# Reordering the first chunk of a fused sequence-block kernel on one core

## The chip, the cores and the metric

The kernel runs on one core of one Trainium2 chip. The metric is the device time of one execution in microseconds, the median of several runs. The engines are called PE (TensorE, matmuls and transposes), DVE (VectorE), ACT (ScalarE), POOL (GpSimd) and SP (SyncE, which only issues DMAs here).

## What is computed

Two stages follow each other on `x` of shape (2, 2048, 1024), both with a residual:

```
x = x + block(layernorm(x))              # block: below, model width 128, 4 layers
x = x + layernorm(x) @ w.T               # w = (nibbles - 8) * scales + w_ortho, 1024 x 1024

def block(x):
    h = x @ Win.T + bin                  # 1024 -> 128
    for each of 4 layers:
        y = silu(layernorm(h, ln1))
        h = h + scl * sconv(y)           # complex exponential filter along the sequence
        y = silu(layernorm(h, ln2) @ W1.T + b1)      # 128 -> 512
        h = h + y @ W2.T + b2                        # 512 -> 128
    return layernorm(h, lnl) @ Wout.T + bout         # 128 -> 1024
```

`sconv` is a first-order recurrence along the sequence with a complex factor p. The kernel splits p into modulus and direction: `y` is turned by a table of powers of the direction (`turn`), a real scan with the modulus (`decay`) runs over 512 positions for the real and the imaginary part, and the result is turned back.

## The kernel before, in words

The sequence is cut into 4 chunks of 512 positions, and there are 2 batch rows (streams). A chunk has 8 stages, stage m being layer m // 2 % 4 of stream m % 2, and 8 token tiles of 128 rows. All engines walk through the same numbered slots (`for n in SLOTS`, -4 to 42), each with its own hand-written order, and meet only at semaphores. Slot n holds, where they exist:

- the mixing of stage n (`mixer_of`): normalise (index 0), `y`, rotation, scans, turning back, additions into `h`
- the MLP of stage n - 1 (`mlp_of`): normalise (index 1), `yn_hi` and `yn_lo`, W1 in three passes of rounded pieces, `ff`, W2, addition into `h`
- the front of one token tile: its layernorm, transposes and the Win product (`fronts_of`, `win_of`)
- the preparation of one 128-row block of `w` (`weight_of`, slots 1 to 8): nibbles unpacked, scaled, `w_ortho` added, transposed, split into `w_hi` and `w_lo`
- from slot 9 on, the last layernorm's product with Wout and the middle layernorm of a tile (`middle_of`), from slot 10 on the big 1024x1024 product of a tile (`big`, L1097 to L1099)

Slots 1 to 9 are those for which `filling(n)` is true: there is no big product yet to fill PE. Stage n + 1 works on the other stream, so the mixing of slot n + 1 needs the MLP's result that slot n adds (L901), and the MLP of slot n + 1 needs the mixing of slot n (L1037, L1040, semaphore `mixed`). PE transposes `h` to tokens for both at the end of a slot (L1077), first for the MLP, which waits for `mixed`.

Steps that the change and the prediction touch, each engine in its own order inside a slot:

- DVE: statistics for index 0 (`stats`, L862 to L867), those of the front tile (`stats_w`, L847 to L854), `yn_lo` (L959), `w_lo` of the previous block (`weight_lo`, L909), unpacking (L992, L993), rotation (L1011), scans (L1018), the copy of the last column `z_last` (L1027), turning back (L1029), the last two additions of mixing (L1037, L1040), the addition of the MLP (`add_mlp`, L901), statistics for index 1.
- ACT: normalise 1 (L577), `yn_hi` (L666), `yn` (L672), the Win result `h_in` (L614), normalise 0 (L577), `y` (L648), `ff` (L695) with the front's `xT` (L588) between, the scaling of the unpacked weights (L702), at the slot's end `w_hi` (L734).
- POOL: `root` 0 (L443 and L445: reciprocal root of the variance by a power, and its product with the mean), `root_w` of the front tile (L426, L430), the doubling of `turn` for a coming layer (`double_table`, L504 to L510; two levels in odd slots up to 5, the last and largest in even slots up to 6), the addition of `w_ortho` (L548), `carry` of the state for the next chunk (L453 to L458), root 1, `bias` (L438).
- PE: MLP features (L1084), half of Win (L1144), W1's first two column blocks (L1217, L1218), the mixer's features (L1084), the third passes (L1225), the front's transposes (L1091), W2 (L1235) with the other two blocks of W1 between, tokens (L1077), transposes of `w` (L1091).

The first mixing of each layer (slots 2, 4 and 6) may not rotate before the doubling of its table is done:

```
if 0 < l and m < STAGES_PER_CHUNK and st == 0:
    dve.wait_ge(table_step, TABLE_STEPS * (LEVELS - SHARED_LEVELS) * l)
```

## Time and profile before

| | us |
|---|---|
| median of 3 runs | 920.68 (920.31 to 921.03) |
| the profiled execution | 924.39 |
| its span | 922.6 |
| PE busy | 842.0 (91%) |
| PE loading weights | 637.8 (69%) |
| DVE busy | 605.2 (66%) |
| ACT busy | 439.3 (48%) |
| POOL busy | 359.9 (39%) |

The profile is one execution, taken by the hardware profiler. An engine's busy time is the time with one of its instructions running; the span runs from the first to the last instruction, and the execution's own time is what was measured around it. The mean granted clock of PE was 0.963 of full speed. In what follows a slot n begins when the last mixing addition (L1040) of slot n - 1 ends; slots 3, 4 and 5 begin at 103.30, 123.25 and 142.64 us of the span.

### The profile page before, as it was taken

The page shows a single profiled execution, that of the slowest core. Times are in us where ns is not written, and L with a number is a line of the kernel's source. Part 1 is how long each engine was busy: PE and PEld are TensorE (multiplying, and loading weights), DVE is VectorE, ACT ScalarE, POOL GpSimd, SP SyncE. Part 2 cuts the span into 40 slices and gives each one's busy share as a digit, 9 for nine tenths or more (in the row PEclk, how much of TensorE's full clock was granted, in tenths as well). Part 3 has the DMA queues.
Part 4 walks back from the last instruction along what each step waited for, and adds up shares of the span by engine and source line. Part 5 has one row for each costly group of instructions (what it writes and reads, how often), then busy time and mean ns, then how long its engine had stood idle before and what let it go on. Part 6 is the DMA issues. An engine that isn't in the chain of part 4 may idle for free.

```text
span 922.6 us, 11595 instructions
## 1 busy us (share of the span) xinstructions
PE 842.0 (91%) x3826; PEld 637.8 (69%) x3826; DVE 605.2 (66%) x1257; ACT 439.3 (48%) x777; POOL 359.9 (39%) x534
## 2 busy tenths in 40 slices
PE   4777777777899999999999999999999999999998
PEld 4565454555577777787777777777777777788886
DVE  6757788777867676778767675756666666334442
ACT  4655665566745454546455555545444443322111
POOL 4546667655534343434434343422222222222210
PEclk9779797888999999999999999999999999999999
DMA  7222121121102111112112111111111111121211
GB/s 275 92 69 80 57 81 58 57 90 60 45 23 73 66 69 69 68 69 70 46 69 70 69 69 46 47 46 39 50 50 47 46 46 46 47 77 61 92 69 46
DMA packets 18705, 61.07 MB, mean 66 GB/s; under 512 B 1939, under 2 KB 3030, under 8 KB 18646
## 3 DMA queue, kind: packets, MB, share of 16 engines
q1 hardware_dynamic: 18596, 60.32, 18.7%
q8 instruction: 31, 0.51, 0.2%
q14 instruction: 28, 0.23, 0.1%
q10 hardware_dynamic: 50, 0.01, 0.0%
HBM read 43.55 MB, written 16.78 MB: 65 GB/s over the span
## 4 chain that ended last, share of the span: by engine, by line
PE 79%; DVE 8%; ACT 8%; issue 4%; POOL 0%; DMA 0%; ACTq 0%; POOLq 0%
PE bank L1097 14%; PE bank L1099 14%; PE bank L1098 14%; PE bank L1235 9%; PE bank L1144 7%; PE bank L1091 5%; PE bank L1084 4%; PE bank L1077 4%; PE bank L1217 3%; ACT normed L577 3%; PE bank L1218 3%; PE bank L1225 2%; DVE z_last L1027 2%; DVE z L1018 1%; DVE z L1011 1%
## 5 line engine op out<-in xcount | busy, mean ns | idle before, releaser
L1097 PE MATMUL bank<-w_hi,x_hi 128*128 128x512 f32 x512 | 210.5, 411 | 1.0 <-DVE x_lo L924 1.0
L1098 PE MATMUL bank<-w_lo,x_hi 128*128 128x512 f32 x512 | 202.2, 395 | 0.0
L1099 PE MATMUL bank<-w_hi,x_lo 128*128 128x512 f32 x512 | 202.2, 395 | 0.0
L695 ACT ACTIVATE ff<-bank,par 128x512 f32<-128x512 f32 x128 | 84.4, 686 | 158.3 <-PE bank L1225 158.3
L443 POOL TENSOR_TENSOR rstd<-var,minus_half 128x4 f32<-128x4 f32 x72 | 76.9, 1068 | 204.6 <-DVE var L867 204.5
L874 DVE TENSOR_TENSOR xr<-bank,xr 128x512 f32<-128x512 f32 x128 | 86.4, 689 | 92.8 <-PE bank L1099 92.8
L426 POOL TENSOR_TENSOR rstd_w<-var_w,minus_half 128x1 f32<-128x1 f32 x64 | 48.5, 758 | 239.7 <-DVE var_w L854 238.2
L1235 PE MATMUL bank<-ff,W2T 128*128 128x512 f32 x256 | 128.8, 602 | 5.9 <-ACT ff L695 5.8
L862 DVE BATCH_NORM_STATS2 bn<-bank 128x6 f32<-128x256 f32 x144 | 54.6, 420 | 92.0 <-PE bank L1077 91.5
L1099 PEld LDWEIGHTS bank<-w_hi,x_lo 128*128 128x128 f32 x512 | 96.1, 188 | 23.7
L577 ACT ACTIVATE normed<-bank,shift,rstd 128x128 f32<-128x128 f32 x288 | 108.2, 466 | 7.1 <-POOL shift L445 7.1
L1097 PEld LDWEIGHTS bank<-w_hi,x_hi 128*128 128x128 f32 x512 | 96.2, 188 | 20.9 <-DVE x_lo L924 1.2
L1098 PEld LDWEIGHTS bank<-w_lo,x_hi 128*128 128x128 f32 x512 | 96.4, 188 | 19.8
L1217 PE MATMUL bank<-yn_hi,W_hi 128*128 128x512 f32 x128 | 79.7, 623 | 3.5 <-ACT yn_hi L666 3.5
L1018 DVE TENSOR_TENSOR_SCAN z<-decay,state,z 128x512 f32<-128x512 f32 x64 | 78.5, 1268 | 0.0
L438 POOL TENSOR_TENSOR xr<-xr,bout_rows 128x1024 f32<-128x1024 f32 x32 | 76.4, 2388 | 0.0
L1144 PE MATMUL bank<-xT,WinT 128*128 128x256 f32 x256 | 68.3, 424 | 7.0 <-ACT xT L588 4.0
L568 ACT ACTIVATE z<-xr,shift_w,rstd_w 128x1024 f32<-128x1024 f32 x32 | 39.5, 1233 | 71.7 <-POOL shift_w L430 71.0
L1084 PE MATMUL bank<-ident,normed 128*128 128x128 f32 x288 | 47.8, 293 | 25.9 <-ACT normed L577 25.6
L1144 PEld LDWEIGHTS bank<-xT,WinT 128*128 128x128 f32 x256 | 54.5, 217 | 17.1 <-issue 8.1
L1235 PEld LDWEIGHTS bank<-ff,W2T 128*128 128x128 f32 x256 | 43.5, 190 | 32.4 <-issue 14.5
L924 DVE TENSOR_TENSOR x_lo<-bank,x_hi 128x512 fp32r<-128x512 f32 x64 | 41.2, 686 | 37.2 <-ACT x_hi L728 37.2
(134 smaller groups left out, 1355.0 us busy)
## 6 DMA issues: line engine op xcount, KB each, us to landing
xr<-in_L_attn_x_dram SPq DMA_DIRECT2D x36, 512.0 KB, 4.1
out_dram<-xr SPq DMA_DIRECT2D x32, 512.0 KB, 2.9
xin<-in_L_attn_x_dram SPq DMA_DIRECT2D x26, 512.0 KB, 3.3
xr<-in_L_ffn_w_ortho_dram SPq DMA_DIRECT2D x8, 512.0 KB, 3.3
xr<-n_L_ffn_base_packed_dram SPq DMA_DIRECT2D x8, 256.0 KB, 3.6
xr<-in_L_attn_W_dram SPq DMA_DIRECT2D x1, 1024.0 KB, 5.1
z<-in_L_attn_Win_dram SPq DMA_DIRECT2D x1, 512.0 KB, 8.2
normed<-in_L_attn_Wout_dram SPq DMA_DIRECT2D x1, 512.0 KB, 6.4
```

The source lines that it names most:

```text
L443: nc.gpsimd.tensor_tensor(rstd[:, i, :], var[:, i, :], minus_half[:, :], ALU.pow).then_inc(rstd_ready[i], 1)
L577: last = nc.scalar.activation(normed[:, lane, r, :], bank[b][:, r * P:(r + 1) * P], ACT.Identity, bias=shift[:, i, r:r + 1], scale=rstd[:, ...
L695: nc.scalar.activation(ff[:, j % 2, :], bank[b][:, :], ACT.Silu, bias=col("b1", layer(c) * FT + j)).then_inc(drained[b], 1)
L874: vv.tensor_tensor(at, bank[b][:, :], at, ALU.add).then_inc(drained[b], 1)
L1018: scans.append(step(vv.tensor_tensor_scan(z[:, part, :], decay[:, l:l + 1].to_broadcast([P, CHUNK]), z[:, part, :], state[:, l, st, part:p ...
L1084: last = tr(ps[:, r * P:(r + 1) * P], normed[:, lane, r, :], ident[:, :])
L1097: mm(ps, hi, w_h, start=first, stop=False)
L1098: mm(ps, hi, w_l, start=False, stop=False)
L1099: return mm(ps, lo, w_h, start=False, stop=last)
L1144: last = mm(bank[b][:, 0:2 * P], WinT[:, q, :], xT[:, q, :], start=(q == 0), stop=(q == K - 1))
L1217: mm(ps[:, :], W1_hi[:, layer(c), at], yn_hi[:, :], start=True, stop=False)
L1235: mm(bank[b][:, :], W2T[:, layer(c), j, :], ff[:, j % 2, :], start=(j == 0), stop=(j == FT - 1)).then_inc(ff_used if j < FT - 1 else fille ...
```

## The change

The change touches the orders inside a slot alone; the same values are computed. Five things move:

- POOL: the addition of `w_ortho` (now `add_ortho`) goes, for blocks 1 to 7, from behind the doubling to right behind root 0. Root 1 goes ahead of `carry`, in all slots.
- ACT: in slots 1 to 9 normalise 0 comes right behind normalise 1, ahead of `yn_hi`; `y` comes ahead of the Win result; the scaling of unpacked weights is gone.
- DVE: it does that scaling itself as a third instruction behind the two of unpacking (`unpack`), for blocks 1 to 7 right behind the statistics for index 0, with `weight_lo` of the previous block behind it, both ahead of the front's statistics.
- DVE: in slots 1 to 9 the MLP's addition comes ahead of the last two additions of mixing.
- PE: in slots 1 to 9 the transposes of the mixer's features come behind the Win matmuls, ahead of W1 (in slot 9 ahead of Wout too).

```
 POOL
                 if m is not None:
                     root(0, m)
+                if w is not None and w > 0:
+                    add_ortho(w)
 ...
-                if w is not None:
-                    pool.wait_ge(deq_ready, w + 1)
-                    pool.wait_ge(w_loaded[w % 2], 32 * (w // 2 + 1))
-                    nc.gpsimd.tensor_tensor(w_nat[w % 2], w_deq, w_nat[w % 2], ALU.add).then_inc(w_ready, 1)
+                if w == 0:
+                    add_ortho(w)
+                if mlp_of(n + 1) is not None:
+                    root(1, mlp_of(n + 1))
                 if m is not None and m + STAGES_PER_CHUNK < STAGES:
                     carry(m)
-                if mlp_of(n + 1) is not None:
-                    root(1, mlp_of(n + 1))
 ACT
                     normalise(1, c, n)
+                    if filling(n) and m is not None:
+                        normalise(0, m, n)
 ...
+                if m is not None:
+                    if c is None or not filling(n):
+                        normalise(0, m, n)
+                    mixer_input(m)
                 if filling(n) and win_of(n) is not None:
                     win_out(win_of(n))
-                if m is not None:
-                    normalise(0, m, n)
-                    mixer_input(m)
 ...
-                        if j == 1 and w is not None:
-                            act.wait_ge(offsets_ready, w + 1)
-                            nc.scalar.activation(w_deq, offsets.rearrange("p i two -> p (i two)"), ACT.Identity,
-                                                 bias=minus_8_scales[:, w:w + 1],
-                                                 scale=col("scales", w)).then_inc(deq_ready, 1)
 DVE
+            def unpack(w):
+                dve.wait_ge(w_loaded[w % 2], 32 * (w // 2 + 1))
+                nib = nibbles_in[w % 2]
+                if w > 0:
+                    dve.wait_ge(w_ready, w)
+                vv.tensor_scalar(offsets[:, :, 0], nib, 15, None, ALU.bitwise_and).then_inc(offsets_ready, 1)
+                vv.tensor_scalar(offsets[:, :, 1], nib, 4, 15, ALU.logical_shift_right,
+                                 ALU.bitwise_and).then_inc(offsets_ready, 1)
+                if w == 0:
+                    dve.wait_ge(tables_shared, 1)
+                dve.wait_ge(offsets_ready, 2 * (w + 1))
+                vv.tensor_scalar(w_deq, offsets.rearrange("p i two -> p (i two)"), col("scales", w),
+                                 minus_8_scales[:, w:w + 1], ALU.mult, ALU.add).then_inc(deq_ready, 1)
 ...
                 if filling(n):
+                    if w is not None and w > 0:
+                        unpack(w)
+                    before = weight_of(n - 1)
+                    if before is not None and mid is None and n > 1:
+                        weight_lo(before)
                     for f in fr[:1]:
                         front_stats(f)
 ...
                     settle(back[0])
+                    if filling(n):
+                        add_mlp(c)
                     step(vv.scalar_tensor_tensor(h[:, st, :], z[:, 0, :], col("scl", l), src[:, st, :],
                                                  ALU.mult, ALU.add))
 ...
-                if filling(n):
-                    add_mlp(c)
 PE
                 if filling(n) and win_of(n) is not None:
                     win(win_of(n), KH, K)
+                if m is not None and filling(n):
+                    to_features(("mixer features", m), 0, ("mixer tokens", m))
 ...
                         if 0 in pieces:
-                            if m is not None and filling(n):
-                                to_features(("mixer features", m), 0, ("mixer tokens", m))
                             pe.wait_ge(yn_lo_ready, c + 1)
```

POOL's order from root 1 at the end of slot 3 to the carry of slot 4. The names are the program's: `rstd` and `shift` are what a root gives, `turned` and `state` the carry, `bout_rows` and `turn` the doubling, `xr` the addition of `w_ortho`. Before:

```order
L443 TENSOR_TENSOR rstd<-var,minus_half 128x4
L445 TENSOR_TENSOR shift<-negmean,rstd 128x4
L443 TENSOR_TENSOR rstd<-var,minus_half 128x4
L445 TENSOR_TENSOR shift<-negmean,rstd 128x4
L426 TENSOR_TENSOR rstd_w<-var_w,minus_half 128x1
L430 TENSOR_TENSOR shift_w<-negmean_w,rstd_w 128x1
L504 TENSOR_SCALAR bout_rows<-turn,power 128x512 x2
L508 TENSOR_TENSOR turn<-bout_rows 128x256
L510 TENSOR_TENSOR turn<-bout_rows 128x256
L548 TENSOR_TENSOR xr<-xr 128x1024
L453 TENSOR_SCALAR turned<-z_last,power 128x2 x2
```

With the change (root is still L443 and L445, the carry L453 to L458, the addition L465, the doubling L510 to L516):

```order
L443 TENSOR_TENSOR rstd<-var,minus_half 128x4
L445 TENSOR_TENSOR shift<-negmean,rstd 128x4
L453 TENSOR_SCALAR turned<-z_last,power 128x2 x2
L456 TENSOR_TENSOR state<-turned 128x1
L458 TENSOR_TENSOR state<-turned 128x1
L443 TENSOR_TENSOR rstd<-var,minus_half 128x4
L445 TENSOR_TENSOR shift<-negmean,rstd 128x4
L465 TENSOR_TENSOR xr<-xr 128x1024
L426 TENSOR_TENSOR rstd_w<-var_w,minus_half 128x1
L430 TENSOR_TENSOR shift_w<-negmean_w,rstd_w 128x1
L510 TENSOR_SCALAR bout_rows<-turn,power 128x512 x2
L514 TENSOR_TENSOR turn<-bout_rows 128x256
```

The carry now stands between the two roots, and the addition of 1,024 columns between root 0 and the doubling.

DVE in slot 4, from the statistics for index 0 (L862) to the addition of the MLP (L901). Before:

```order
L862 BN_STATS bn<-bank 128x6 x2
L866 TENSOR_SCALAR negmean<-bn 128x4
L867 TENSOR_SCALAR var<-bn 128x4
L847 BN_STATS bn_w<-xin 128x6 x2
...
L959 TENSOR_TENSOR yn_lo<-yn,yn_hi 128x512
L909 TENSOR_TENSOR w_lo<-bank,w_hi 128x4x128 x2
L992 TENSOR_SCALAR xr<-xr 128x512
L993 TENSOR_SCALAR xr<-xr 128x512
L1011 TENSOR_TENSOR z<-y,turn 128x512 x2
...
L1037 SCALAR_TENSOR_TENSOR h<-z,par,h 128x512
L1040 SCALAR_TENSOR_TENSOR h<-z,par,h 128x512
L901 SCALAR_TENSOR_TENSOR h<-bank,par,h 128x512
```

With the change:

```order
L865 BN_STATS bn<-bank 128x6 x2
L869 TENSOR_SCALAR negmean<-bn 128x4
L870 TENSOR_SCALAR var<-bn 128x4
L921 TENSOR_SCALAR xr<-xr 128x512
L922 TENSOR_SCALAR xr<-xr 128x512
L927 TENSOR_SCALAR xr<-xr,par,minus_scales 128x1024
L912 TENSOR_TENSOR w_lo<-bank,w_hi 128x4x128 x2
L850 BN_STATS bn_w<-xin 128x6 x2
...
L904 SCALAR_TENSOR_TENSOR h<-bank,par,h 128x512
L1052 SCALAR_TENSOR_TENSOR h<-z,par,h 128x512
L1055 SCALAR_TENSOR_TENSOR h<-z,par,h 128x512
```

Unpacking (L921, L922), with the scaling (L927) behind it, and `w_lo` now come ahead of the front's statistics; the MLP's addition (L904) comes first of the three additions.

PE in slot 9, where the first product with Wout is. Before:

```order
L1084 MATMUL bank<-ident,normed 128x128 x8
L1077 MATMUL bank<-ident,h 128x128 x4
L1097 MATMUL bank<-Wout_hi,fin_hi 128x512
...
L1099 MATMUL bank<-Wout_hi,fin_lo 128x512
L1217 MATMUL bank<-yn_hi,W_hi 128x512
L1218 MATMUL bank<-yn_hi,W_lo 128x512
...
L1084 MATMUL bank<-ident,normed 128x128 x4
L1225 MATMUL bank<-yn_lo,W_hi 128x512 x2
```

With the change:

```order
L1097 MATMUL bank<-ident,normed 128x128 x8
L1090 MATMUL bank<-ident,h 128x128 x4
L1097 MATMUL bank<-ident,normed 128x128 x4
L1110 MATMUL bank<-Wout_hi,fin_hi 128x512
...
L1112 MATMUL bank<-Wout_hi,fin_lo 128x512
L1232 MATMUL bank<-yn_hi,W_hi 128x512
```

The second transposes of `normed`, the mixer's features, stand ahead of the six Wout matmuls and of W1 now.

## Rows read from the trace of the kernel before

**Rows 1.** Busy time by stretch: us, then PE, PEld, DVE, ACT, POOL, clock, DMA

```profile
123.00:143.00 20.00, 14.92 (x70) 10.11 (x71) 16.73 (x30) 12.33 (x22) 14.14 (x17) 0.98 0.19 66
...
260.00:607.00 347.00, 346.55 (x1639) 266.74 (x1637) 241.56 (x499) 176.02 (x318) 139.38 (x184) 1.00 0.17 61
```

**Rows 2.** Chain of waits, slot 4: start us, us, what

```profile
126.83 1.16 ACT normed L577 x3
...
134.01 1.29 DVE z L1011 x2
...
137.71 2.17 DVE z_last L1027
```

**Rows 3.** Instructions of line L1027: ns min/median/max, first and last start

```profile
L1027 DVE COPY z_last<-z x24: 168/169/2155, 46.1 to 579.5; 128x2 f32<-128x2 f32 x24
```

**Rows 4.** Timeline of POOL, slot 4: start us, us, what, idle before

```profile
126.39 1.01 POOL L443 TENSOR_TENSOR rstd<-var,minus_half 128x4 f32<-128x4 f32 x1
...
132.42 1.01 POOL L510 TENSOR_TENSOR turn<-bout_rows 128x256 f32<-128x256 f32 x1
136.88 2.95 POOL L548 TENSOR_TENSOR xr<-xr 128x1024 f32<-128x1024 f32 x1 [3.44 <-issue]
```

**Rows 5.** Timeline of PE, after slots 3, 5 and 9

```profile
123.31 0.99 PE L1077 MATMUL bank<-ident,h 128*128 128x128 f32 x5 [2.67 <-DVE h L1040]
...
162.44 0.86 PE L1077 MATMUL bank<-ident,h 128*128 128x128 f32 x3 [1.79 <-DVE h L1040]
...
243.25 0.66 PE L1077 MATMUL bank<-ident,h 128*128 128x128 f32 x4 [0.88 <-DVE h L1040]
```

**Rows 6.** Timeline of DVE, slot 4

```profile
130.32 0.99 DVE L959 TENSOR_TENSOR yn_lo<-yn,yn_hi 128x512 fp32r<-128x512 f32 x1 [2.66 <-ACT yn_hi L666]
...
132.44 0.41 DVE L992 TENSOR_SCALAR xr<-xr 128x512 int32<-128x512 int32 x1
132.77 0.96 DVE L993 TENSOR_SCALAR xr<-xr 128x512 int32<-128x512 int32 x1
...
141.88 0.75 DVE L1040 SCALAR_TENSOR_TENSOR h<-z,par,h 128x512 f32<-128x512 f32 x1
142.55 0.75 DVE L901 SCALAR_TENSOR_TENSOR h<-bank,par,h 128x512 f32<-128x512 f32 x1
```

**Rows 7.** Timeline of POOL, slot 9

```profile
226.04 2.34 POOL L438 TENSOR_TENSOR xr<-xr,bout_rows 128x1024 f32<-128x1024 f32 x1
```

**Rows 8.** Timeline of POOL, slot 0: the carry's first two and its last

```profile
56.82 0.57 POOL L453 TENSOR_SCALAR turned<-z_last,power 128x2 f32<-128x2 f32 x2
...
57.62 0.19 POOL L458 TENSOR_TENSOR state<-turned 128x1 f32<-128x1 f32 x1
57.77 1.04 POOL L443 TENSOR_TENSOR rstd<-var,minus_half 128x4 f32<-128x4 f32 x1
```

**Rows 9.** Timeline of PE, slots 2 and 3

```profile
91.69 0.40 PE L1218 MATMUL bank<-yn_hi,W_lo 128*128 128x512 f32 x1
93.20 0.63 PE L1084 MATMUL bank<-ident,normed 128*128 128x128 f32 x4 [1.12 <-ACT normed L577]
...
110.53 0.79 PE L1217 MATMUL bank<-yn_hi,W_hi 128*128 128x512 f32 x1 [0.87 <-ACT yn_hi L666]
...
111.98 0.63 PE L1218 MATMUL bank<-yn_hi,W_lo 128*128 128x512 f32 x1
...
113.43 0.78 PE L1225 MATMUL bank<-yn_lo,W_hi 128*128 128x512 f32 x1
```

**Rows 10.** Timeline of POOL, slots 2 and 6: the doubling's last instruction

```profile
90.70 0.73 POOL L510 TENSOR_TENSOR turn<-bout_rows 128x256 f32<-128x256 f32 x1
...
171.98 0.72 POOL L510 TENSOR_TENSOR turn<-bout_rows 128x256 f32<-128x256 f32 x1
```

**Rows 11.** Chain of waits, slots 2 and 6: the rotation

```profile
94.68 1.29 DVE z L1011 x2
...
174.13 1.29 DVE z L1011 x2
```

**Rows 12.** Timeline of PE, slot 9: the first Wout matmul

```profile
231.19 0.77 PE L1097 MATMUL bank<-Wout_hi,fin_hi 128*128 128x512 f32 x1
```

More of the change, by code:

```diff
@@ L459, in carry, with add_ortho @@
                                         ALU.subtract).then_inc(state_ready, 1)
+            def add_ortho(w):
+                pool.wait_ge(deq_ready, w + 1)
+                pool.wait_ge(w_loaded[w % 2], 32 * (w // 2 + 1))
+                nc.gpsimd.tensor_tensor(w_nat[w % 2], w_deq, w_nat[w % 2], ALU.add).then_inc(w_ready, 1)
             power_steps = [0]
@@ L962, in _ @@
                     prep_lo(0)
-                before = weight_of(n - 1)
-                if before is not None and mid is None:
-                    weight_lo(before)
                 if mid is not None:
@@ L986, in _ @@
                                      ALU.mult).then_inc(tables_shared, 1)
-                if w is not None:
-                    dve.wait_ge(w_loaded[w % 2], 32 * (w // 2 + 1))
-                    nib = nibbles_in[w % 2]
-                    if w > 0:
-                        dve.wait_ge(w_ready, w)
-                    vv.tensor_scalar(offsets[:, :, 0], nib, 15, None, ALU.bitwise_and)
-                    vv.tensor_scalar(offsets[:, :, 1], nib, 4, 15, ALU.logical_shift_right,
-                                     ALU.bitwise_and).then_inc(offsets_ready, 1)
+                if w == 0:
+                    unpack(w)
                 if m is not None:
@@ L1045, in _ @@
                     prep_lo(-1)
-                if filling(n):
-                    add_mlp(c)
                 if mlp_of(n + 1) is not None:
                     stats(1, mlp_of(n + 1))
-                if c is not None and not filling(n):
+                if c is not None and (m is None or not filling(n)):
                     add_mlp(c)
```

## The prediction

> **What bounds the kernel now.** I read first the busy times by stretch: from 260 us on, TensorE (PE) is busy 346.55 of 347 us at full granted clock, while in the first chunk's slot 4 it is busy 14.92 of 20 us [rows 1]. Only the first chunk's slots, up to about 260 us, can give or take time; what the change does later lies beside a full PE. Next, the chain of waits in slot 4: one serial loop passes from one slot's mixing to the next, PE transposes, GpSimd's (POOL) roots, ScalarE's (ACT) normalising, PE, ACT's `y`, VectorE's (DVE) rotation, scans, the copy of `z_last`, and the additions into `h` [rows 2]. The copy holds that chain 2.17 us for 128x2 elements, against a median of 169 ns over all 24 copies [rows 2, 3]. The POOL timeline says why: `w_nat` is added there from 136.88 for 2.95 us, to 139.83, when the copy ends too [rows 2, 4]. Last, PE's idle time at the end of each slot, before the next one's first transposes: 2.67 after slot 3 (the seven slots 1 to 4 and 6 to 8 lie between 2.60 and 2.75), 1.79 after slot 5 and 0.88 after slot 9 [rows 5]. That gap is all that separates the end of the MLP's last matmul from the end of mixing. **It is the slack of the second chain**, W1, `ff`, W2: whatever shortens mixing alone wins at most part of it.
>
> **The change, part by part.**
>
> *ACT's dequantisation* leaves ACT (1.25 us a slot, beside idle time) and becomes a third DVE instruction after the two unpacking ones (0.41 us alone [rows 6]). A 128x512 float addition takes DVE 0.75 us [rows 6], so I bound the new 128x1024 one by 0.7 and 1.3 us. DVE does all this right after its statistics, where it idled 2.66 us [rows 6]. Cost on the path by itself: nothing, covered by that idle time; if the cover went, some 1.5 us a slot.
>
> *The addition of `w_ortho`* moves on POOL ahead of the front's root and of the table doubling, so it no longer meets the copy: mixing gets 2.17 - 0.17 = 2.0 us shorter in slots 1 to 8. In return everything behind it on POOL is later by its own length. The nearest row, the same shape on POOL, takes 2.34 us [rows 7].
>
> *The carry* moves from in front of root 1 (where POOL idled) to between root 1 and root 0. Unhindered its four instructions took 0.99 us, 56.82 to 57.81 [rows 8], and the next started 0.04 us before that end: 0.95 us.  Its new neighbour is the unpacking, and POOL and that stretch each other: 0.96 instead of 0.41 us at 132.77, beside the doubling [rows 4, 6]. I take 1.5 us between 0.95 and 1.9: the lower end is the clean row, the upper adds what three DVE instructions of 0.4 to 0.7 us could hold up. In slot 4 root 0, which started at 126.39 and takes 1.3 us with its product, would be done at 126.39 + 1.5 + 1.3 = 129.2, 5.9 us after the slot's start at 123.25. Slots that begin with PE at its 1.2 GHz level, where a pass of W1 takes 0.63 and not 0.40 us (slots 3 and 2 in [rows 9]), I put 0.4 us later for their transposes. I take 6.2 us for all, where normalise 1 ends at 127.99, 4.7 us in [rows 2].
>
> The Trainium skill (SBUF — State Buffer, Who interferes with whom) says that a DVE instruction in a 2-port mode and a POOL one exclude each other for a whole instruction. The copy that ends with POOL's addition agrees. By that rule the carry would stand at its upper end, and the sum would be 5.5 us.
>
> *ACT and PE*: normalise 0 now precedes `yn_hi`, and its features are transposed before W1. `y` gets some 1 to 2 us earlier, yet the MLP waits for normalise 0. In odd slots: 6.2 + 1.5 (normalise) + 0.9 (four transposes, 0.66 us at the 2.4 GHz level [rows 5]) + 1.9 (four W1 passes, 110.53 to 111.98 for three and 0.4 more) = 10.5 us, against L1225 at 113.43 - 103.30 = 10.13 now [rows 9]. W2 ends 0.4 us **later**. In even slots the transposes waited 1.12 us for normalise 0 behind the W1 passes (slot 2 in [rows 9]); that wait goes, and `yn_lo` is the next thing late, leaving 0.8 to 1.1 us.
>
> *The MLP's addition before the last two mixing additions*. If W2 is the last to end, 3 x 0.75 us of DVE work lie behind it [rows 6], 2.3 with what lies between, before PE may start the next slot. So a slot bound by the MLP changes by (W2's shift) + 2.3 - (its gap now):
> - slot 1: -0.5 + 2.3 - 2.6 = -0.8
> - slot 2: -1.1 + 2.3 - 2.7 = -1.5
> - slots 3, 5, 7: +0.4 + 2.3 less 2.7, 1.8, 2.7 = 0.0, +0.9, 0.0; I round the sum up to +1.2, PE being at 1.2 GHz for more of slot 5
> - slot 8: -0.8 + 2.3 - 2.7 = -1.2
>
> *Slots 4 and 6: the table.* The first rotation of layers 1 to 3 waits for POOL's doubling. It ended at 133.43 in slot 4 for a rotation at 134.01, and at 172.70 for 174.13 in slot 6 [rows 2, 4, 10, 11]. Carry (1.5) and addition (2.34) now stand before it, so rotation waits until about 137.0 and 176.5, 3.0 and 2.4 us later than now. The copy gives 2.0 back, the addition before the end takes 0.7: +1.7 and +1.1 us. In slot 2 the doubling ended at 91.43 for a rotation at 94.68, 3.3 us early [rows 10, 11], so it does not decide there.
>
> *Slot 9.* The bias addition (2.34 us) already stood before root 0 [rows 7]; the carry, 0.95 us here, joins it, and normalise 0 runs from about 231.0 to 232.5, ahead of `yn_hi`. Its transposes, now ahead of the Wout matmuls, hold those from 231.19 [rows 12] to about 233.3. W1 and DVE's work on Wout follow 2.1 us late; of that the transposes that no longer stand behind W1 give back 0.6 to 1.3 us, as PE's clock will have it. W2 ends 0.8 to 1.5 us later, the gap is only 0.88 us, so between 0.8 + 2.3 - 0.9 = +2.2 and +2.9: +2.6 us.
>
> Sum: -0.8 - 1.5 + 1.2 + 1.7 + 1.1 - 1.2 + 2.6 = **+3.1 us**. Against the profiled execution (924.39 us, of which the span is 922.6) that is 927.5; against the median of 920.68, which stands 3.7 us lower, **923.8 us**.
>
> **Rivals.** A difference of 0.2%, 1.84 us, is about what a measurement of this kernel can tell from none.
>
> *A, 50%: slower, as summed.* New waits (table, normalise 0 behind the carry, DVE's additions behind W2) eat what the copy gave. Its own range is +1.9 to +6 us, 922.6 to 926.7. A tenth of all, within these 50%, is that POOL and DVE exclude each other for whole instructions, so that the carry costs 1.9 us in slots 3 to 8: 6 x 0.4 = 2.4 more, 926.2 us. For it: the gaps above, which are far smaller than the 16 us that eight freed copies suggest.
>
> *B, 30%: faster.* One mechanism: the carry slips through between DVE's instructions at 0.95 us. Then slots 3 to 8 each gain 0.55 us on mine (6 x 0.55 = 3.3), PE idles less and is at 2.4 GHz through W1 in slots 3, 5, 7 and 9, where a pass takes 0.63 us at the slow level against 0.40 [rows 9], some 0.8 us for four: 3.1 - 3.3 - 3.2 = -3.4, or 917.3 us. It decides if root 0 is done before about 5.4 us of a slot. Against it: DVE's unpacking starts just when root 1's product and the carry want to run.
>
> *C, 20%: no change within 1.84 us.* The doubling is late by under 1 us in slots 4 and 6 and the rest cancels: about 920.7.
>
> That the copy stays blocked gets no chance of its own: in slots 2, 4, 6, 7 and 8 POOL has nothing long left to run by then, and in slots 3 and 5, where the doubling may still run, W2 ends last anyway.
>
> **The numbers.** Range 915.5 to 928.5: B's value and A's upper end, each with 1.8 us more, for which PE's clock can go either way, above all after slots 4 and 6, at whose ends it would idle some 4 us. Faster 0.30, same 0.20, slower 0.50.
>
> **What would show it.** Right: copies of `z_last` at 0.17 us throughout; DVE idle before L904 (the MLP's addition) on PE's W2 in slots 2, 3, 5, 7, 8; DVE idle before L1024 on POOL's table in slots 4 and 6, rotation near 14 us after the slot's start; normalise 0 waiting on POOL's shift; PE's gap before the slot's first transposes about 2.3 us; slot 9 above 22 us long. Wrong: root 0 ready with normalise 1's end, PE gaps under 2 us, slots of 18 us or less. Then W2 ends earlier than I have it, and the kernel is faster.

## The result, and the profile after

The changed kernel took **932.51 us** (931.61 to 933.9, 4 runs) against 920.49 us (920.1 to 921.03, 4 runs): a ratio of 1.0134, 95% interval 1.0119 to 1.0149. It is 12.0 us slower; the forecast was 3.1 us, and 932.5 lies above its range. The profiled execution took 931.61 us, its span is 929.8 us, PE's mean granted clock 0.956.

Busy time by stretch, slot 4 and the full stretch that answers to [rows 1] (us, then PE, PEld, DVE, ACT, POOL, clock, DMA):

```profile
122.40:144.10 21.70, 14.66 (x68) 9.68 (x68) 14.09 (x29) 11.22 (x21) 11.93 (x15) 0.93 0.18 61
267.00:614.00 347.00, 346.54 (x1639) 266.84 (x1637) 249.91 (x499) 176.07 (x317) 113.35 (x184) 1.00 0.18 61
```

PE has 14.7 us of work in slot 4, 14.9 before, in a slot that is 2.3 us longer. From 267 us on it is as full as it was, and what follows slot 9 takes 679.9 us for 679.4, so the loss lies in the first chunk. The chain of waits through slot 4, from the carry on (start us, us, what), answers to [rows 2] and [rows 4]:

```profile
125.83 0.96 POOL turned L453 x2
...
127.21 0.99 POOL rstd L443
...
128.43 2.35 POOL xr L465
...
131.57 3.59 POOL bout_rows L510 x2
135.16 0.07 issue
135.23 0.73 POOL turn L514
135.96 0.70 POOL turn L516
...
136.75 1.29 DVE z L1024 x2
...
140.46 0.18 DVE z_last L1040
```

Before, this chain ran through ACT's `y` to the rotation at 134.01, 10.76 us into the slot. Now it runs through POOL: carry, root 0, addition, doubling. The rotation starts 14.37 us into the slot, at the table's end. The copy of the last column is free in all 24 cases, against a maximum of 2,155 ns in [rows 3] (ns min/median/max, first and last start), but the line below it is new: a rotation instruction of 2,865 ns, where 694 was the longest before.

```profile
L1040 DVE COPY z_last<-z x24: 168/169/170, 45.7 to 586.7; 128x2 f32<-128x2 f32 x24
L1024 DVE TENSOR_TENSOR z<-y,turn x64: 678/684/2865, 42.0 to 769.5; 128x512 f32<-128x512 f32 x64
```

That instruction is in slot 1. DVE's timeline there (start us, us, what, idle before):

```profile
69.21 0.81 DVE L927 TENSOR_SCALAR xr<-xr,par,minus_scales 128x1024 f32<-128x1024 int32 x1
69.93 3.47 DVE L1024 TENSOR_TENSOR z<-y,turn 128x512 f32<-128x512 f32 x2
73.32 2.45 DVE L1031 TENSOR_TENSOR_SCAN z<-decay,state,z 128x512 f32<-128x512 f32 x2
75.81 0.17 DVE L1040 COPY z_last<-z 128x2 f32<-128x2 f32 x1
```

and POOL's:

```profile
70.15 2.70 POOL L465 TENSOR_TENSOR xr<-xr 128x1024 f32<-128x1024 f32 x1 [3.47 <-issue]
```

The scaling on DVE releases POOL's addition just as DVE begins the two rotations. They take 3.47 us instead of 1.29. What the copy gave back (2.15 - 0.17 us) the rotation takes.

The end of slot 7 shows the changed order of the additions on DVE:

```profile
205.34 0.75 DVE L904 SCALAR_TENSOR_TENSOR h<-bank,par,h 128x512 f32<-128x512 f32 x1 [2.49 <-PE bank L1248]
206.01 0.74 DVE L1052 SCALAR_TENSOR_TENSOR h<-z,par,h 128x512 f32<-128x512 f32 x1
206.79 0.75 DVE L1055 SCALAR_TENSOR_TENSOR h<-z,par,h 128x512 f32<-128x512 f32 x1
```

DVE idles 2.49 us with the mixing's result ready but for its last two additions, until W2 is done. PE's idle time ahead of the first transposes, after slots 3, 6, 7 and 9, answers to [rows 5]:

```profile
122.44 1.09 PE L1090 MATMUL bank<-ident,h 128*128 128x128 f32 x8 [2.46 <-DVE h L1055]
...
187.53 1.97 PE L1090 MATMUL bank<-ident,h 128*128 128x128 f32 x8 [5.30 <-DVE h L1055]
...
207.59 0.44 PE L1090 MATMUL bank<-ident,h 128*128 128x128 f32 x2 [2.46 <-DVE h L1055]
...
249.95 0.90 PE L1090 MATMUL bank<-ident,h 128*128 128x128 f32 x4 [2.53 <-DVE h L1055]
```

2.46 us where W2 ends last; 5.30 where the table does; 2.53 us after slot 9, where it was 0.88. Slot 9 on PE:

```profile
233.45 1.08 PE L1097 MATMUL bank<-ident,normed 128*128 128x128 f32 x4 [3.08 <-ACT normed L583]
...
236.52 1.09 PE L1097 MATMUL bank<-ident,normed 128*128 128x128 f32 x4 [1.14 <-ACT normed L583]
237.26 0.78 PE L1110 MATMUL bank<-Wout_hi,fin_hi 128*128 128x512 f32 x1
```

and DVE behind it:

```profile
240.18 0.69 DVE L877 TENSOR_TENSOR xr<-bank,xr 128x512 f32<-128x512 f32 x1 [0.49 <-PE bank L1112]
240.91 1.29 DVE L850 BATCH_NORM_STATS2 bn_w<-xr 128x6 f32<-128x512 f32 x2
...
242.60 1.29 DVE L1024 TENSOR_TENSOR z<-y,turn 128x512 f32<-128x512 f32 x2
```

The Wout matmuls begin 11.01 us into the slot, 8.28 before [rows 12]. DVE's work on their result stands in its queue ahead of the rotation, which starts 16.35 us into the slot instead of 13.64. Both chains end late here, within 0.4 us of each other: the turning back at 247.79 us and W2 at 247.42.

Slot by slot (us, from one mixing's end to the next). The second profile is e17's for the kernel before and e16's for the changed one (below). The forecast is that of the whole change:

| slot | before, two profiles | after, two profiles | difference | forecast |
|---|---|---|---|---|
| 1 | 29.71 / 26.52 | 30.80 / 27.96 | +1.1 / +1.4 | -0.8 |
| 2 | 24.54 / 24.56 | 23.47 / 23.54 | -1.1 / -1.0 | -1.5 |
| 3, 5, 7 | 59.67 / 59.76 | 60.84 / 62.65 | +1.2 / +2.9 | +1.2 |
| 4 | 19.38 / 19.98 | 21.68 / 22.13 | +2.3 / +2.2 | +1.7 |
| 6 | 20.37 / 19.39 | 22.14 / 21.68 | +1.8 / +2.3 | +1.1 |
| 8 | 20.20 / 20.19 | 18.71 / 19.21 | -1.5 / -1.0 | -1.2 |
| 9 | 20.28 / 20.28 | 23.65 / 23.61 | +3.4 / +3.3 | +2.6 |
| sum | | | +7.1 / +10.1 | +3.1 |

### The profile page after: what moved, and what is told of

The parts are those of the page before. It is cut to its first block, busy times and chain, and to the rows that moved or that the text cites. A ratio compares the mean times of both kernels' runs of the same rounds, so it can differ in the third digit from the quotient of the medians.

```text
span 929.8 us, 11601 instructions
## 1 busy us (share of the span) xinstructions
PE 839.7 (90%) x3826; PEld 638.3 (69%) x3826; DVE 607.6 (65%) x1265; ACT 431.9 (46%) x769; POOL 321.7 (35%) x534
## 3 DMA queue, kind: packets, MB, share of 16 engines
q1 hardware_dynamic: 18596, 60.32, 18.7%
## 4 chain that ended last, share of the span: by engine, by line
PE 77%; POOL 8%; DVE 6%; ACT 5%; issue 3%; DMA 0%; DVEq 0%; POOLq 0%; ACTq 0%
PE bank L1110 14%; PE bank L1112 14%; PE bank L1111 14%; PE bank L1248 10%; PE bank L1104 5%; PE bank L1157 4%; PE bank L1090 4%; PE bank L1097 3%; PE bank L1232 3%; PE bank L1233 3%; PE bank L1238 3%; ACT normed L583 2%; POOL rstd L443 2%; POOL bout_rows L510 1%; DVE z L1024 1%
## 5 line engine op out<-in xcount | busy, mean ns | idle before, releaser
L443 POOL TENSOR_TENSOR rstd<-var,minus_half 128x4 f32<-128x4 f32 x72 | 77.5, 1076 | 334.8 <-DVE var L870 334.8
L1157 PE MATMUL bank<-xT,WinT 128*128 128x256 f32 x256 | 65.8, 413 | 9.0 <-ACT par L626 5.0
L1090 PE MATMUL bank<-ident,h 128*128 128x128 f32 x256 | 44.4, 306 | 29.9 <-DVE h L1055 29.9
L1097 PEld LDWEIGHTS bank<-ident,normed 128*128 128x128 f32 x288 | 36.4, 149 | 44.4 <-issue 38.7
```

The costliest lines, as they stand in the source:

```text
L443: nc.gpsimd.tensor_tensor(rstd[:, i, :], var[:, i, :], minus_half[:, :], ALU.pow).then_inc(rstd_ready[i], 1)
L1090: last = tr(ps[:, r * P:(r + 1) * P], src[:, r * P:(r + 1) * P], ident[:, :])
L1097: last = tr(ps[:, r * P:(r + 1) * P], normed[:, lane, r, :], ident[:, :])
L1157: last = mm(bank[b][:, 0:2 * P], WinT[:, q, :], xT[:, q, :], start=(q == 0), stop=(q == K - 1))
```

## The experiments

Each kernel was timed against the kernel before on the same chip. Slots are those of its own profile. The medians come from several chips, on which the kernel before itself had 919.6 to 921.5 us. A difference between two medians below can therefore be off by some 2 us; where it matters, the difference by the ratios is given too. Profiles of one unchanged kernel differ by up to 0.6 us in the means of slots 3, 5, 7 and of slots 4, 6.

| kernel | median us | ratio, interval | slots 3, 5, 7 (mean) | 4, 6 (mean) | 9 |
|---|---|---|---|---|---|
| before | 920.49 | | 19.89 | 19.88 | 20.28 |
| after | 932.51 | 1.0134 [1.0119, 1.0149] | 20.28 | 21.91 | 23.65 |
| e1 carry back | 922.37 | 1.0006 [0.9991, 1.0021] | 19.46 | 20.57 | 21.58 |
| e2 MLP's addition back | 917.87 | 0.9952 [0.9932, 0.9971] | 17.36 | 21.32 | 22.94 |
| e3 POOL's addition back | 936.21 | 1.0155 [1.0131, 1.0179] | 20.98 | 22.31 | 23.45 |
| e4 e1 and e2 together | 909.92 | 0.9865 [0.9844, 0.9887] | 16.29 | 20.06 | 21.65 |
| e5 normalise 0 back | 929.26 | 1.0095 [1.0065, 1.0126] | 20.21 | 21.70 | 21.58 |
| e7 only the MLP's addition | 928.57 | 1.0076 [1.0049, 1.0104] | 20.30 | 20.42 | 19.91 |
| e8 e4, doubling first | 903.41 | 0.981 [0.9781, 0.9838] | 16.30 | 18.61 | 21.66 |
| e9 e8, slot 9 as it was | 901.03 | 0.9779 [0.9756, 0.9802] | 16.05 | 18.78 | 18.83 |
| e10 only the carry | 924.66 | 1.0041 [1.002, 1.0061] | 20.09 | 20.48 | 20.25 |
| e11 only the dequantisation | 910.66 | 0.9897 [0.9866, 0.9927] | 18.00 | 19.44 | 18.77 |
| e12 e9, addition later in slot 1 | 902.18 | 0.9803 [0.9773, 0.9834] | 16.28 | 18.57 | 19.17 |
| e14 only normalise 0 | 920.42 | 1.0007 [0.9991, 1.0022] | 19.94 | 19.63 | 20.72 |
| e15 e11, doubling first | 907.11 | 0.9867 [0.9834, 0.99] | 17.74 | 18.37 | 18.76 |

### The carry: e1 and e10

e1 is the changed kernel with root 1 behind the carry again; e10 is the kernel before with root 1 ahead of it.

```
 POOL, e1 (e10 the other way round)
-                if mlp_of(n + 1) is not None:
-                    root(1, mlp_of(n + 1))
                 if m is not None and m + STAGES_PER_CHUNK < STAGES:
                     carry(m)
+                if mlp_of(n + 1) is not None:
+                    root(1, mlp_of(n + 1))
```

> The changed kernel (932.5 us) with one thing undone: POOL's carry stands ahead of root 1 again. Its profile has root 0 start 4.8 to 5.2 us after a slot's start, where it could start at 3.1 to 3.5. Theory P (root 0 behind the carry holds normalise 0, and through it yn_hi, W1 and W2, and the table): about 1.0 us less in slots 3, 5, 7, 8 each, 1.7 in slots 4 and 6, 1.0 to 1.5 in slot 9: 8 to 9 us in all, 924. Theory Q (the carry is off the path, the loss is the MLP's addition ahead of mixing's last two and POOL's addition): no more than 1 us, 931 to 933.

> The kernel before (about 921 us) with one thing of the change alone: root 1 ahead of the carry on POOL. There normalise 0 runs some 4 us after root 0 is ready, so a root 0 that is 1 to 1.7 us later reaches nobody: within 1 us of the kernel before. Rival: the carry alone costs what undoing it gave in e1_carry_back, 10 us, or a good part of it through the later doubling in slots 4 and 6 (it ended 0.6 and 1.4 us ahead of rotation): +1 to +3 us from that.

The carry's place costs the changed kernel 932.5 - 922.4 = 10.1 us (11.8 by the ratios), and the kernel before 3.8 us (the difference of 0.41%), where at most 1 us had been expected. POOL in slot 4 of e1, which begins at 121.86:

```profile
123.73 1.23 POOL L443 TENSOR_TENSOR rstd<-var,minus_half 128x4 f32<-128x4 f32 x1 [4.09 <-DVE var L870]
...
125.26 1.00 POOL L443 TENSOR_TENSOR rstd<-var,minus_half 128x4 f32<-128x4 f32 x1
```

Root 0 starts 3.40 us into slot 4 with the carry back, 4.78 in the changed kernel and 3.14 in the kernel before. So the carry between the two roots accounts for 1.38 of the 1.64 us. The other 0.26 us is there without it: root 1 takes longer beside DVE's early unpacking (its first instruction 1.23 us here and 1.16 in the changed kernel, 1.04 before). In the changed kernel the delay reaches the ends of slots 2 and 4 to 9, which are 0.7 to 2.1 us shorter in e1, as either the table or W2 hangs on root 0. In the kernel before the carry sets root 0 back by 0.98 us against root 1 in slots 3 to 6; slots 3, 5 and 7 lengthen by 0.2 us on average and 4 and 6 by 0.6, no more than two profiles of one kernel differ.

### The order of the additions: e2 and e7

```
 DVE, e2 (e7 the other way round, in the kernel before)
-                    if filling(n):
-                        add_mlp(c)
                     step(vv.scalar_tensor_tensor(h[:, st, :], z[:, 0, :], ...
 ...
+                if filling(n):
+                    add_mlp(c)
                 if mlp_of(n + 1) is not None:
                     stats(1, mlp_of(n + 1))
```

> The changed kernel with one thing undone: the MLP's addition stands behind mixing's last two additions again. Theory Q: in slots 3, 5, 7, 8 (and 2 in part) DVE waits for W2 with mixing's last two additions behind it, so 2.2 us come off each of those; 0.7 us off slots 4, 6 and 9, which the mixing chain sets: 10 to 13 us in all, 920 to 922. Theory P alone: slots are set by what comes before W2, and only 0.7 us a slot come off, some 6 us, 926.

> The kernel before (920.9 us) with one thing of the change alone: the MLP's addition ahead of mixing's last two. There W2 ended 2.6 us before mixing, so DVE has not to wait for it; mixing's end moves by the addition's own 0.67 us in slots 1 to 8 and by some 1.4 us in slot 9: +6 to +7 us, 927. Rival: the tokens of the next mixing start that much earlier and give it back, so no more than +1 us.

This is the dearest part: 14.6 us in the changed kernel (16.8 by the ratios). PE's timeline at the end of slot 3 of e2, behind the last four W2 matmuls:

```profile
117.25 2.06 PE L1248 MATMUL bank<-ff,W2T 128*128 128x512 f32 x4
119.15 0.60 PE L1090 MATMUL bank<-ident,h 128*128 128x128 f32 x4
120.16 0.66 PE L1090 MATMUL bank<-ident,h 128*128 128x128 f32 x4 [0.41 <-DVE h L904]
```

With the mixing's additions first, its result is ready when W2 ends: PE goes on with the transposes for the next MLP at once and idles 0.41 us for the others, where the changed kernel idles 2.46 us. The slots 3, 5 and 7 are 2.9 us shorter on average than in the changed kernel, while 4 and 6, which hang on the table, give 0.6. Alone in the kernel before, the edit costs 7.0 us by the ratio (0.76%). Its profile shows only 0.5 us more on average in slots 3 to 7 and 1.0 us less in slot 2, and was itself 2.7 us under its median. Where the rest of the 7.0 us lies stays open.

### Both undone: e4

Both edits above, in the changed kernel.

> Both undone, carry and MLP's addition. If P and Q are two separate losses they add up: 932.5 - 8.5 - 11 = 913, below the kernel before (920.5). If both remove the same wait, it stays near the better of the two, 920.

909.9 us, below both kernels. What is left of the change is worth 10.6 us, and the two edits together cost 22.6 us, somewhat less than the two taken one by one from the whole (10.1 + 14.6 = 24.7; by the ratios 24.8 against 28.5). **Two moves of a few instructions turn a gain of 1.35% into a loss of 1.34%.**

### The dequantisation: e11 and e3

e11 is the kernel before with this part alone: unpacking, scaling and `w_lo` early on DVE, the addition early on POOL. e3 is the changed kernel with only POOL's addition behind the doubling again.

```
 POOL, e3
-                if w is not None and w > 0:
-                    add_ortho(w)
 ...
-                if w == 0:
+                if w is not None:
                     add_ortho(w)
```

> The kernel before with the dequantisation's part of the change alone: unpacking, scaling and w_lo early on DVE, POOL's addition of w_ortho early. Copies of z_last at 0.17 us, 2 us less mixing in slots 3, 5, 7, 8, of which W2 lets through about 1.9 (1.2 in slot 5); the doubling 2.3 us later, so slots 4 and 6 gain 0 to 1; slot 1 nothing, since the addition blocks the second rotation. 913 to 915. Rival: the addition and unpacking cost POOL and DVE as much elsewhere as they free, 919 to 922.

> The changed kernel with one thing undone: POOL adds w_ortho behind the table doubling again in slots 2 to 6 (the unpacking and scaling stay early on DVE). If the table is what slots 4 and 6 wait for: rotation there comes 2.3 us earlier, 4 to 5 us in all, 928. If something else holds rotation there: the same 932, and DVE idles before rotation in slots 4 and 6 on ACT's y.

The whole gain is in this part: -9.8 us. But the place of the addition matters as much as its being early. In e3 it starts beside DVE's chain, in slot 3 beside the turning back:

```profile
119.03 3.67 DVE L1040 TENSOR_TENSOR z<-z,turn 128x512 f32<-128x512 f32 x2
```

with POOL's

```profile
119.46 2.69 POOL L465 TENSOR_TENSOR xr<-xr 128x1024 f32<-128x1024 f32 x1
```

and in slots 1, 2, 4, 6 and 8 beside the rotation (3.47 to 3.49 us). So the expected gain of 4 to 5 us did not come. The rotation in slot 4 does start earlier, 12.80 us into the slot for 14.37, but takes 3.49 us for 1.29, the slot is 0.6 us longer, and e3 is 3.7 us slower than the changed kernel. Right behind root 0, as in the changed kernel, it stands beside `w_lo` in slot 2 and the front's statistics in slots 2 to 8, which keep their 1.27 us for two.

### Slot 1: e12

e9 with one wait on POOL: the addition of block 0 starts when both rotations of slot 1 are done.

```
                 if w == 0:
+                    pool.wait_ge(y_rotated, 2 * m + 2)
                     add_ortho(w)
```

> e9_and_slot_9_back (901.0 us), where in slot 1 POOL's addition of w_ortho waits until both rotations have been done. In all runs with the scaling on DVE the second rotation of slot 1 ended with that addition (3.47 us for the two instead of 1.29). Theory: it is held by the addition, so the two take 1.3 us here. If the scans, which read two operands in SBUF too, let the addition run beside them, 2.2 us come off slot 1, 899; if they hold it, it blocks the copy of z_last by about 2 us again as it did before the change, and nothing comes off, 901.

DVE in slot 1:

```profile
69.52 1.29 DVE L1029 TENSOR_TENSOR z<-y,turn 128x512 f32<-128x512 f32 x2
70.73 4.53 DVE L1036 TENSOR_TENSOR_SCAN z<-decay,state,z 128x512 f32<-128x512 f32 x2
```

and POOL:

```profile
70.94 3.23 POOL L465 TENSOR_TENSOR xr<-xr 128x1024 f32<-128x1024 f32 x1 [4.67 <-DVE z L1029]
```

The rotation is back at 1.29 us and the scans take 4.53 instead of 2.45. Rotation, scans and copy together are 1.29 + 2.45 + 2.15 = 5.89 us in the kernel before, 3.47 + 2.45 + 0.17 = 6.09 in the changed one and 1.29 + 4.53 + 0.17 = 5.99 here. POOL's addition costs this chain 2.0 to 2.2 us **wherever** it meets it in slot 1; a wait only chooses where. The time is that of e9 within the intervals.

### Normalise 0 and the features: e5, e14, e15

e5 takes the move out of the changed kernel; e14 has it alone, in the kernel before. e15 is e11 with the doubling ahead of the front's root in slots 2 to 6 (the diff at e8).

```
 ACT, e14
                     normalise(1, c, n)
+                    if filling(n) and m is not None:
+                        normalise(0, m, n)
 PE
+                if m is not None and filling(n):
+                    to_features(("mixer features", m), 0, ("mixer tokens", m))
```

> The changed kernel (932.5 us) with one thing undone: normalise 0 and the transposes of the mixer's features stand behind yn and W1's first passes again, in slots 1 to 9. If moving them delays W1 behind root 0 (my step on normalise 0): W2 ends 0.3 to 0.7 us earlier in slots 3, 5 and 7, 0.7 later in slot 8, rotation and Wout in slot 9 come 2 us earlier: 3 us in all, 929 to 930. If the earlier y was worth something: slower, 934 or more.

> The kernel before with one edit alone: the normalisation of root 0 right behind that of root 1, the mixer's features ahead of W1's matmuls (in slot 9 ahead of Wout's), y ahead of win_out; all else in its old place. Theory 'the second scan starts earlier': with the MLP's result still the last addition, each slot gains only where W2 has slack to the mixing, so 0.3 to 0.9 us a slot and 914 to 918 us in all. Theory 'W1 waits behind the features': W2 ends later by the features' time, so the MLP ends the slots and the time is 920 to 925 us. Slot 9 alone: up to 2 us longer, since Wout's matmuls come behind.

> The dequantisation part alone (910.7 us) with the doubling ahead of the front's root in slots 2 to 6. If the table ends slots 2, 4 and 6 there: each 1.0 to 1.4 us shorter and slots 3 and 5 unchanged, 907 us. If normalise 0's move is worth something only once the table is early, this stays 4 to 6 us above the 901.0 us of the kernel that has both. If that move is worth nothing even then, 901 to 903 us.

Alone it is worth nothing (920.42 against 919.8 us). ACT's `y` in slot 3 of e14:

```profile
108.07 0.78 ACT L648 ACTIVATE y<-bank,par 128x512 f32<-128x512 f32 x1
```

and DVE:

```profile
108.84 1.28 DVE L912 TENSOR_TENSOR w_lo<-bank,w_hi 128x512 fp32r<-128x512 f32 x2
110.04 0.51 DVE L995 TENSOR_SCALAR xr<-xr 128x512 int32<-128x512 int32 x1
110.46 0.67 DVE L996 TENSOR_SCALAR xr<-xr 128x512 int32<-128x512 int32 x1
111.06 1.28 DVE L1014 TENSOR_TENSOR z<-y,turn 128x512 f32<-128x512 f32 x2
112.26 4.52 DVE L1021 TENSOR_TENSOR_SCAN z<-decay,state,z 128x512 f32<-128x512 f32 x2
```

`y` is done at 108.85, but `w_lo` and the unpacking stand before the rotation in DVE's queue until 111.1; and the freed copy only gave its wait to the scans (4.52 us). Behind the dequantisation part the move brings 0.7 us (e11 to e4; 2.9 by the ratios), as slots 4 and 6 wait for the table and slot 9 pays 2.9 us for it. With the table early and slot 9 left alone it brings 907.1 - 901.0 = 6.1 us (e15 to e9; 8.1 by the ratios). In the changed kernel taking it out gives 3.3 us, 2.1 of them in slot 9. The same edit is worth 0, +6 or -3 us, by what stands around it.

### The table and slot 9: e8 and e9

```
 POOL, e8 (e4 with this)
-                if n >= 0:
+                if n in (0, 1) or n > 6:
                     for f in fr[2:] if n == 0 else fr[:1]:
                         ...
                         double_table(lev, l)
+                if 1 < n <= 6:
+                    for f in fr[:1]:
+                        for q in after(f):
+                            root_w(0, q)
 ACT, e9 (and PE's features alike)
-                    if filling(n) and m is not None:
+                    if filling(n) and n < BACK - 1 and m is not None:
                         normalise(0, m, n)
```

> Carry and MLP's addition back as in e4_carry_and_add_back (909.9 us), and in slots 2 to 6 POOL does the front's root behind the doubling, not ahead of it. In that run the table was still what slots 2, 4 and 6 waited for (rotation 0.1 us behind the doubling's end, at 13.25 to 14.75 us), and the front's root waited for DVE until 8.4 us. The doubling should end 1.2 to 1.5 us earlier: 3.5 to 4.5 us in all, 905.5 to 906.5. If the doubling, coming earlier, blocks DVE's instructions with two inputs (yn_lo, rotation) or is held by them, less than 2 us.

> e8_doubling_before_front_root with normalise 0 and its features in slot 9 alone back in their old place behind yn and W1. Slot 9 took 21.7 us in e4_carry_and_add_back, with the Wout matmuls behind the features; it took 20.3 in the kernel before. Expected 1.5 to 2.5 us less than e8, 904. If the bias addition on POOL is what sets slot 9, no change.

With the front's root out of its way the doubling ends earlier, and slots 4 and 6 lose 1.45 us on average: the table was their bound. In slot 9 the old place of normalise 0 gives 2.83 us (21.66 to 18.83) and the time 2.4 us. e9, at 901.03 us, is 2.2% faster than the kernel before and 31.5 us faster than the changed one.

### The unchanged kernels again

> The kernel before, unchanged, for a second profile. Its first one took 924.39 us, 3.7 more than its median, and slot 1 in the profiles of the variants falls into two groups, about 27.5 and 30.5 us. Expected: a profile of 919 to 922 us whose slots 1 and 5 are shorter than in the first (PE's clock at 2.4 GHz where it was 1.2), the others within 0.3 us. If instead all slots differ a little, the sums by slot are good to no more than 3 us.

> The changed kernel unchanged, for a second profile: if slot 1 falls in two groups whatever the kernel does, its 30.8 us may read 28 here and the span 927; else 929 to 930 with slots 4, 6 and 9 at 21.7, 22.1 and 23.6 us.

> The kernel before, a third profile: if its profiled runs sit above the median by chance, the span is 918 to 919 us and the difference lies in one or two slots, most likely slot 1 at 27.5 us; if the profiler itself costs it 3 to 4 us, the span is again 922 to 923 us.

These gave 924.6 us for the kernel before (its median in that comparison 922.13 us over 10 runs, the ratio to the same kernel 1.0021 [1.0, 1.0042]), 921.04 for it once more, and 932.09 for the changed one. The profiles did not all do what was expected of them: e13's came out like the first and not shorter, and e16's slot 1 was 28.0 us as in one of its theories, but its span 930.3 us and not 927.

Of the kernel before, the profile at 921.04 differs from the other two most in slot 1, 26.53 against 29.71 and 29.76 us, and next in slot 6, 1.0 us shorter. PE's timeline shows why slot 1 does, first in the profile of before:

```profile
43.74 6.74 PE L1144 MATMUL bank<-xT,WinT 128*128 128x256 f32 x16 [1.19 <-ACT xT L588]
```

then in the third one:

```profile
44.00 3.69 PE L1144 MATMUL bank<-xT,WinT 128*128 128x256 f32 x16 [1.19 <-ACT xT L588]
```

These 16 Win matmuls run across the end of slot 0. After the same wait they run once at the lower of PE's two levels, 1.2 GHz (granted clock 0.50 from 43.5 to 48.5 us), and once at 2.4 GHz (1.00 in the same stretch), 3.05 us apart. From 40 to 43 us the granted clock was 0.50 in both; what lifts it at 43 us in one and at 50 us in the other, no run shows. So the profile I argued from was one with the long slot 1, and its 3.7 us over the median are mostly that.

The changed kernel's two profiles differ in the same way:

```profile
44.10 6.03 PE L1157 MATMUL bank<-xT,WinT 128*128 128x256 f32 x16 [1.19 <-ACT xT L594]
```

in the first, and in the second

```profile
44.19 3.69 PE L1157 MATMUL bank<-xT,WinT 128*128 128x256 f32 x16 [1.19 <-ACT xT L594]
```

The second one's slot 1 was 2.85 us shorter, yet its span 0.5 us longer: slots 3, 5 and 7 took 1.8 us more, and slot 8 and what follows slot 9 some more.

## Why the prediction was wrong

Its direction and most of its steps held; the sum was 4 times too small. In its own order:

- *The dequantisation on DVE costs nothing*: held. The scaling takes 0.81 us, inside the 0.7 to 1.3 given. e11 gains 9.8 us. Unpacking so early slows root 1 by 0.26 us, which no term had.
- *The addition frees the copy, 2.0 us shorter in slots 1 to 8*: held in slots 2 to 8. **In slot 1 this step failed.** Block 0's addition does not move behind root 0; it comes when the scaling is done, and DVE's scaling is done just ahead of the rotation. I asked only whether the addition still meets the copy, and not what it meets instead. The term was -0.8 us and measured +1.1 and +1.4 us: the rotation's +2.2 and the addition's +0.7 against the copy's -2.0. Nor did the MLP bound this slot, as the term had it: W2 was done at 74.86 us, 2.4 us ahead of the first addition.
- The Trainium skill (SBUF — State Buffer, Who interferes with whom) says that a DVE instruction with two inputs in SBUF contends with a GpSimd instruction that reads SBUF. Rotation (3.47 for 1.29 us), scans (4.53 for 2.45) and turning back (3.67 for 1.29) agree with it beside POOL's addition of `w_ortho`; beside POOL's doubling, which reads SBUF too, the rotation takes only 1.42 us. I had used that section for the carry alone.
- *The carry, 1.5 us*: held. Root 0 was 1.64 us later in slot 4, 1.38 of it by the carry and 0.26 by the slower root 1; the 1.9 that whole exclusion would have given was not reached.
- *Slots bound by the MLP: W2's shift + 2.3 less the gap*: the formula held, W2's end plus 2.3 to 2.4 us ending slots 2, 3, 5, 7 and 8. W2's shift was right within 0.4 us in slots 2 and 8. Of the six odd slots seen, W2 ended 17.1 to 17.7 us into three, where it had ended 17.3 to 18.0 before, and 18.7 to 19.0 us into the other three (5 in the first profile, 3 and 7 in the second). For slot 7 the rows show PE at its lower level for longer, first the changed kernel's second profile:

```profile
197.45 1.91 PE L1104 MATMUL bank<-ident,xin 128*128 128x128 f32 x8
199.15 1.45 PE L1248 MATMUL bank<-ff,W2T 128*128 128x512 f32 x2
```

 and its first, where the same work took 1.03 and 1.02 us:

```profile
199.11 1.03 PE L1104 MATMUL bank<-ident,xin 128*128 128x128 f32 x8
199.98 1.02 PE L1248 MATMUL bank<-ff,W2T 128*128 128x512 f32 x2
```

- *Slots 4 and 6, the table*: the mechanism held, the size was low, +2.2 and +2.0 us on average for +1.7 and +1.1. Rotation began 14.37 us into slot 4, not 13.75. My own terms, 133.43 + 1.5 + 2.34, make 137.3 and I wrote 137.0; the rest is 0.1 us more each for root 0's delay, for addition and doubling, and for the wait behind them.
- *Slot 9, +2.6 us*: measured +3.4, and by two chains that end together. W2 ended 1.7 and 1.9 us later than before, not 0.8 to 1.5; by the forecast's own formula that alone makes 1.7 + 2.3 - 0.9 = +3.1. Mixing came as late (last by 0.4 us in the first profile, earlier by 0.2 in the second): Wout came 2.7 us late instead of 2.1, DVE's additions and statistics on it with it, and the rotation behind them. Their place in the queue is in the code; I followed PE's queue and not DVE's.
- *The conversion to the median*: I took 3.7 us off because the profiled execution stood that far above it, as if the changed kernel's would too. The kernel after has its profile 0.9 us below its median. So the first two profiles are only 7.2 us apart, 4.8 less than the medians (12.0). The Win group does not account for that, though it lifted the profile of before, as it was slow in both first profiles and fast in both second ones: slot 1 differs by +1.1 and +1.4. The second two spans are 11.1 us apart, with 1.7 us more in the odd slots, 0.5 each in slots 6 and 8, and 0.9 outside slots 1 to 9.

So against the forecast of 3.1 the failed steps are slot 1 (+2.1 us on average), slot 9 (+0.8), the table (+1.4 for the two), W2 in the odd slots (0 to 1.7, with PE's level), slot 2 (+0.4) and what lies between profile and median (4.8 us by the first pair of profiles, 1.0 by the second). Slots 1 to 9 sum to 7.1 and 10.1 us; no run shows where the last 1.0 us lies. Rival A was the right one; its upper end of +6 allowed for none of the first three going wrong together, and rival B had its 30% on a carry that slips through: it took 1.38 us and not 0.95, and root 0 was done 6.1 us into slot 4, not before 5.4. A slot gap is a slack between two chains, and that reading was sound; what I missed sat in queues that the change leaves as they are.

## What to carry to other kernels

- When a long instruction is moved away from one it blocks, list what it meets in its new place **in every slot**, the irregular first and last ones above all. An exclusion between two engines is moved, not removed, unless the new neighbour is free of it.
- Where two chains end a slot and their results go to different consumers, add first the one whose consumer comes first. Putting the late one in front made both wait: 14.6 us here.
- Value an edit beside the others. Normalise 0's move was worth 0, +6 or -3 us. And take a second profile of both kernels before an absolute time is built on one: 3 us of one slot were PE's level in one group of matmuls.

## What the runs showed of the hardware

- POOL's addition of 128x1024 floats holds DVE's rotation, scans, turning back or copy for 2.0 to 2.4 us, whichever it meets (1.29 to 3.47, 2.45 to 4.53, 1.29 to 3.67, 0.17 to 2.15 us).
- Whether the addition is stretched too went with which of the two began first. In slot 4 of e3 it began 0.02 us ahead of the rotation and took 2.37 us, its length alone being 2.35; begun during the first of two rotations it took 2.70 us (slot 1 of the changed kernel), during the first scan 3.23 us (e12).
- Beside `w_lo`, one input of which is a PSUM bank, and beside statistics it stretches nothing (1.27 to 1.29 us).
- POOL's doubling beside the same rotation costs DVE little and POOL more. In slot 3 of the changed kernel the rotation takes 1.42 us for 1.29, and beside it and `yn_lo` the doubling's first two instructions take 2.39 us for the 1.21 that the same two take in slot 1.
- PE's level after a wait is not the same from run to run: 6.74 us (granted clock 0.50) and 3.69 us (1.00) for the same 16 matmuls behind the same 1.19 us of idle time.
